# Semaphores set on POOL, an earlier program head, and the ffn r projection moved into the next period

### What does this kernel compute?

```
x = L0(x, ctx_2048, mask)    # grouped-query cross attention: q from x, k and v from ctx, softmax, projection, norm
x = L1(x, ctx_2048)          # recurrent block (RWKV), below
x = L2(x, ctx_2048, mask)    # multi-head cross attention with norms, then an MLP of 2048
x = L3(x, ctx_2048)          # recurrent block, other weights

# L0, the part that the change reorders
q = x @ Wq + bq;  k = ctx @ Wk + bk;  v = ctx @ Wv + bv

# recurrent block: s over the 100 tokens, 32 heads of 16
s = k_t v_t + w_t * s;  out_t = r_t (u k_t v_t + s)
x1 = x + (groupnorm(out) * g) @ Wo.T
xc = layernorm(x1);  sx2 = xc shifted by one token - xc
rr = sigmoid((xc + sx2 * ffn_maa_r) @ Wfr.T)
kk = square(relu((xc + sx2 * ffn_maa_k) @ Wfk.T))
y  = x1 + rr * (kk @ Wfv.T)
```

### Which lines change?

SP no longer sets the semaphores; POOL does, with the one for the first inputs last. Ahead of the other weights SP issues the query weights by themselves, and their landing is counted with the first quarter of x; the first queries wait for these alone. The keys of the first sequence are computed in bank 0 ahead of the last pair of queries, and POOL makes the masked queries after the first pair. In the recurrent block the first half of the ffn r projection goes from the end of a period to the start of the next one, behind the means and ahead of reduction 6. Its mixes are made ahead of step 14 instead of after it, its tanh follows it into the next period, and POOL's product of step 13 waits for VectorE's product of step 15 (`kv` 16). The diff, with its context cut:

```diff
@@ -87,7 +87,7 @@
 
         self.wide = [self.psum[:, 2 * i:2 * i + 2, 0:2 * N] for i in range(4)]
-        self.input_head = self.new_signal("input_head", 16)
+        self.input_head = self.new_signal("input_head", 32)
         self.input_rest = self.new_signal("input_rest", 48)
         self.constants = self.new_signal("constants", 16)
@@ -114,6 +114,9 @@
 
         waited = 0
+        if not after:
+            (a, b), spans = spans[0], spans[1:]
+            sp.dma_start(self.arena[:, a:b], source(a, b)).then_inc(self.input_head.sem, 16)
         for n, (a, b) in enumerate(spans):
             if after:
@@ -128,10 +131,12 @@
             self.load(sp, (1, 2, 3))
 
-    def lead(self, sp):
+    def lead(self, pool):
 
         for s in self.signals:
-            sp.sem_inc(s.sem, 1)
+            if s is not self.input_head:
+                pool.sem_inc(s.sem, 1)
+        pool.sem_inc(self.input_head.sem, 1)
 
     def wait_before(self, eng, after):
@@ -174,7 +179,6 @@
         def _(sp):
             core.load(sp, (0,))
-            core.lead(sp)
             for layer in stack:
                 layer.sync(sp)
@@ -187,6 +191,7 @@
         @block.gpsimd
         def _(pool):
+            core.lead(pool)
             for layer in stack:
                 layer.gpsimd(pool)
@@ -485,6 +490,13 @@
                     pe.wait_ge(m.n2.lnv.sem, m.n2.lnv.at(t, 1))
                 m.n1.pe_mean(pe, lambda c: X[:, c, ds(g + 1, N)], f)
+            if tail:
+                wait(pe, "ffn_mix", t, 8)
+                if rec:
+                    wait(pe, "mix_term", i, 20)
+                elif back:
+                    wait(pe, "bonus", b, 1)
+                project_half("fr", m.xr2, 0, 4, "ffn_r_sum")
             if back:
                 reduce(6, b)
@@ -629,13 +641,6 @@
                     wait(pe, "r", f, 1)
                 project_half("fk", m.xk2, 1, 3, "ffn_k_sum")
-
-                wait(pe, "ffn_mix", b, 8)
-                if front:
-                    wait(pe, "mix_term", f, 20)
-                elif rec:
-                    wait(pe, "bonus", i, 1)
-                project_half("fr", m.xr2, 0, 4, "ffn_r_sum")
 
         turns(pe, body)
@@ -837,12 +842,12 @@
                     wait(dve, "gate_sum", i, 2)
                 mix_term(4)
-
-            step(14)
             if back:
                 for c in range(C):
                     dve.scalar_tensor_tensor(seq(m.xr2)[:, c], seq(m.sx2)[:, c], vec("ffn_maa_r", c),
                                              m.xs2[:, c, :, 1:E], ALU.mult, ALU.add).then_inc(sem("ffn_mix"), 1)
+
+            step(14)
 
             step(15)
@@ -889,8 +894,10 @@
                 decay(i, 1)
             if tail:
-                wait(act, "ffn_r_sum", t, 2)
-                act.activation(half(m.thr, 1), full(5), ACT.Tanh, scale=0.5).then_inc(sem("ffn_tanh"), 1)
+                wait(act, "group_done", t)
+                for h in range(2):
+                    wait(act, "ffn_r_sum", t, h + 1)
+                    act.activation(half(m.thr, h), full(4 + h), ACT.Tanh, scale=0.5).then_inc(sem("ffn_tanh"), 1)
 
             start(3)
@@ -1029,9 +1036,6 @@
                     wait(act, "ffn_relu", b, h + 1)
                     act.activation(half(m.kk, h), half(m.ff, h), ACT.Square).then_inc(sem("ffn_squared"), 1)
-                wait(act, "ffn_r_sum", b, 1)
-                wait(act, "group_done", b)
-                act.activation(half(m.thr, 0), full(4), ACT.Tanh, scale=0.5).then_inc(sem("ffn_tanh"), 1)
 
         turns(act, body)
@@ -1060,6 +1064,8 @@
                     add_token(4)
                 if rec:
+                    if n == 13:
+                        wait(pool, "kv", i, 16)
                     pool.tensor_tensor(sv, sv, rb, ALU.mult).then_inc(sem("r_states"), 1)
 
@@ -1113,7 +1119,7 @@
         return vec[:, VN.index(n), c:c + 1]
 
-    weights = s("weights", 64)
+    weights = s("weights", 48 if after else 32)
     q_sum = s("q_sum", 2)
     q_ready = s("q_ready", 8)
@@ -1150,7 +1156,7 @@
     def sync(sp):
         n = C * D + 2 * C * KV
-        core.load_weights(sp, after, spans(start, start + n, 2) + spans(left, w_end, 2),
+        core.load_weights(sp, after, [(start, start + C * D), (start + C * D, start + n), (left, w_end)],
                           lambda a, b: dram[name + "_w"][:, a - start:b - start] if b <= start + n else
                           dram[name + "_w"][:, n + a - left:n + b - left], lambda k: weights.sem)
@@ -1175,7 +1181,7 @@
         if after:
             core.wait_before(pe, after)
-        pe.wait_ge(weights.sem, weights.at(1))
+            pe.wait_ge(weights.sem, weights.at(1))
 
         def queries(t, first):
@@ -1188,18 +1194,18 @@
         queries(0, True)
         core.wait_before(pe, after)
-        with pe.Fori(1, pairs) as t:
+        pe.wait_ge(weights.sem, weights.at(1))
+        with pe.Fori(1, pairs - 1) as t:
             queries(t, False)
-        pe.wait_ge(q_ready.sem, q_ready.at(pairs))
-
-        def keys(t, u, chunks):
+
+        def keys(t, u, chunks, at=6):
 
             if 0 in chunks:
                 pe.wait_ge(v_ready.sem, v_ready.at(t, 4 * u))
             for k in chunks:
-                mm = pe.matmul(bank[6][:, 0:S], Wk[:, k, :], ctxt[u % 2][:, k, :], start=k == 0, stop=k == C - 1)
+                mm = pe.matmul(bank[at][:, 0:S], Wk[:, k, :], ctxt[u % 2][:, k, :], start=k == 0, stop=k == C - 1)
             if C - 1 in chunks:
                 mm.then_inc(k_sum.sem, 1)
@@ -1293,7 +1299,9 @@
                 values(t, u, 0, first)
 
-        keys(0, 0, range(C))
+        keys(0, 0, range(C), 0)
+        queries(pairs - 1, False)
+        pe.wait_ge(q_ready.sem, q_ready.at(pairs))
         turns(pe, step)
         pe.wait_ge(attention_ready.sem, attention_ready.at(TURNS))
@@ -1442,9 +1450,9 @@
         act.wait_ge(weights.sem, weights.at(1))
 
-        def keys(t, u):
+        def keys(t, u, at=6):
             act.wait_ge(k_sum.sem, k_sum.at(t, u + 1))
-            act.activation(kT[u % 2], bank[6][:, 0:S], ACT.Identity, bias=vec_("bk", 0)).then_inc(k_ready.sem, 1)
+            act.activation(kT[u % 2], bank[at][:, 0:S], ACT.Identity, bias=vec_("bk", 0)).then_inc(k_ready.sem, 1)
 
         def step(t, q, first, last):
@@ -1487,7 +1495,7 @@
             copy(2)
 
-        keys(0, 0)
+        keys(0, 0, 0)
         act.wait_ge(zeroed.sem, zeroed.at(1))
         turns(act, step)
@@ -1503,7 +1511,7 @@
 
     def gpsimd(pool):
-        pool.wait_ge(q_ready.sem, q_ready.at(pairs))
+        pool.wait_ge(q_ready.sem, q_ready.at(1))
 
         def masked(t, u, first):
```

### What does the profiler show before the change?

One profiled execution on the slowest core, in us unless ns is written; L12 is line 12 of the kernel. 1 busy time (PEld: TensorE's weight loads), 2 busy tenths in 40 slices (PEclk: granted clock), 3 DMA queues, 4 the chain that ended last, 5 costly groups with the idle time before them and its releaser, 6 DMA issues.

```text
span 3216.0 us, 54227 instructions
## 1 busy us (share of the span) xinstructions
PE 2880.1 (90%) x18304; PEld 2244.7 (70%) x18304; DVE 1985.7 (62%) x4824; ACT 1361.0 (42%) x3457; POOL 664.9 (21%) x436
## 2 busy tenths in 40 slices
PE   6999998878999999689999998899987889999986
PEld 6555555866888887586545544799987768888866
DVE  2778777348899999523555555210100689999993
ACT  0888887522343333253444444321321233333332
POOL 0011010024444444200000000000000444444440
PEclk9999999978999999799999999899998889999998
DMA  2100100323333333200000000300002333332340
GB/s 102 35 25 31 33 31 3 124 63 93 83 88 88 87 83 93 79 26 19 20 19 27 18 28 1 144 1 0 0 0 85 85 94 86 88 88 83 87 115 19
DMA packets 96305, 182.76 MB, mean 57 GB/s; under 512 B 10138, under 2 KB 87514, under 8 KB 92862
## 3 DMA queue, kind: packets, MB, share of 16 engines
q1 hardware_dynamic: 96190, 181.27, 18.3%
HBM read 171.34 MB, written 9.90 MB: 56 GB/s over the span
## 4 chain that ended last, share of the span: by engine, by line
PE 64%; DVE 13%; issue 11%; ACT 8%; DMA 1%; POOL 1%; DVEq 0%; SPq 0%; ACTq 0%; POOLq 0%
PE psum L466 18%; PE psum L271 11%; PE psum L1812 5%; PE psum L1694 4%; PE psum L1259 3%; DVE psum L665 3%; PE psum L457 2%; ACT arena L1460 2%; ACT arena L2002 2%; PE psum L1749 2%; PE psum L1707 2%; PE psum L473 2%; PE psum L1271 2%; DVE arena L688 2%; PE psum L247 2%
## 5 line engine op out<-in xcount | busy, mean ns | idle before, releaser
L466 PE MATMUL psum<-arena 128*128 128x200 f32 x4096 | 785.9, 351 | 87.1 <-DVE arena L844 34.4
L466 PEld LDWEIGHTS psum<-arena 128*128 128x128 f32 x4096 | 733.6, 200 | 175.5 <-issue 110.2
L1063 POOL TENSOR_TENSOR arena<-arena 128x800 f32<-128x800 f32 x256 | 455.5, 1779 | 513.5 <-DVE psum L665 513.4
L680 DVE TENSOR_TENSOR_SCAN arena<-arena,psum 128x808 f32<-128x808 f32 x256 | 469.9, 1836 | 59.9 <-PE psum L457 47.2
L271 PE MATMUL psum<-arena 128*128 128x200 f32 (+1 forms) x2048 | 354.0, 335 | 21.7 <-DMA arena<-L_w 20.3
L271 PEld LDWEIGHTS psum<-arena 128*128 128x128 f32 x2048 | 351.2, 192 | 23.4 <-DMA arena<-L_w 20.3
L1460 ACT ACTIVATE arena<-arena 100x361 f32<-100x361 f32 x512 | 300.5, 590 | 76.9 <-DVE arena L1371 75.3
L1045 POOL TENSOR_TENSOR arena<-arena 128x800 f32<-128x800 f32 x80 | 140.4, 1755 | 856.0 <-DVE arena L688 695.9
L1371 DVE CUSTOM_DVE_ANT_0 arena<-psum,arena 100x361 f32<-100x361 f32 x512 | 254.0, 529 | 45.5 <-ACT arena L1460 37.9
L665 DVE TENSOR_TENSOR psum<-arena 128x808 f32<-128x808 f32 x256 | 262.5, 1025 | 4.6 <-DVE arena L680 0.5
L1259 PEld LDWEIGHTS psum<-arena 100*128 100x128 f32 x1536 | 145.9, 141 | 131.1 <-ACT arena L1472 60.3
(11 more groups left out here) (129 smaller groups left out, 4069.1 us busy)
## 6 DMA issues: line engine op xcount, KB each, us to landing
arena<-v_rows SPq DMA_DIRECT2D x512, 202.0 KB, 3.2
arena<-ctxT SPq DMA_DIRECT2D x32, 722.0 KB, 4.3
arena<-L_w SPq DMA_DIRECT2D x8, 1152.0 KB, 15.2
arena<-L_w SPq DMA_DIRECT2D x8, 1024.0 KB, 9.8
v_rows<-arena SPq DMA_DIRECT2D x32, 202.0 KB, 2.1
arena<-L_fc SPq DMA_DIRECT2D x4, 1024.0 KB, 7.8
arena<-L_pj SPq DMA_DIRECT2D x4, 1024.0 KB, 15.6
arena<-xT SPq DMA_DIRECT2D x4, 800.0 KB, 9.9
```

What stands on the lines that cost most here:

```text
L466: mm = pe.matmul(chunk(bank, j), m.W[n][:, k, c * P:(c + 1) * P], src[:, k, :], start=k == 0, stop=k == C - 1)
L680: dve.tensor_tensor_scan(m.ring[n % 4].rearrange("p j e -> p (j e)"), m.we[:, cc].rearrange("p j e -> p (j e)"), m.kv, 0.0, ALU.mult, ALU. ...
L1063: pool.tensor_tensor(sv, sv, rb, ALU.mult).then_inc(sem("r_states"), 1)
```

### How fast was the old version?

| what | value |
|---|---|
| median of 3 runs | 3214.15 us (3211.52 to 3218.05) |
| the profiled execution, its span | 3217.8 us, 3216.0 us |
| TensorE matmuls busy | 2880.1 us (90%) |
| VectorE, ScalarE, POOL busy | 62%, 42%, 21% |
| chain that ended last: TensorE, VectorE, issue, ScalarE | 64%, 13%, 11%, 8% |
| SP's first transfer issued (first quarter of x) | 0.75 us |
| granted clock, mean of the span | 0.95 |

### What did the forecast say?

In the recurrent layers the chain of waits was taken to run through TensorE for most of a period. From 3214 us, 13 us at the head and 28 us of waits for the mixes came off: 3173 us, range 3152 to 3194 us.

### What happened to the run time?

The kernel now needs 1.7% less time.

The new kernel took 3160.23 us in the median of 4 runs (3156.59 to 3164.47), the kernel before 3215.24 us beside it (3211.52 to 3218.05). The ratio is 0.9828, with a 95% interval of 0.9814 to 0.9841: 55 us less, 1.7%. The profiled execution of the new kernel has a span of 3158.0 us, against 3216.0.

A forecast was written before the change was run, and what follows sets the result against it.

The forecast's parts named there:

- 13 us at the head: Program head: query weights issued at about 1.5 us, queries starting near 10.5 us and scores following the last query save 13 us.
- 28 us in the recurrent layers: End of the recurrent periods: of TensorE's 34.4 us waiting for VectorE's mixes, about 28 us are saved, VectorE being nearly full.
- the wait for the mixes would go: Before the r projection: the mixes are ready before the means end and meet no POOL product; 34.4 us in 12 waits.
- the means, moved into the gap, would fill it: End of a period: the means fill TensorE's wait before the r projection; reduction some 2.8 to 4.4 us earlier.
- near 10.5 us: Head: queries start then, once query weights and first input quarter have landed and POOL has set the last semaphore.
- the 3.4 forecast: Head: with keys and masks done earlier, scores follow the last query, for about 3.4 us net of the keys' matmuls.
- The way to the slower side: VectorE's longer chain delays the reduction 1.4 us or more in 16 periods; with slow POOL about 3236 us; slower 0.04.

### Why the time came out at 3160 us

The forecast was 3173 us, from 13 us at the head and 28 us in the recurrent layers; the measured time is 13 us lower, and inside the range. By the rows the head gave less than forecast and the recurrent layers more, so two misses partly cancel.

**The main cause.** In the recurrent layers TensorE reached the ffn r projection before VectorE had made its four mixes, at the end of 12 of the 16 periods. The mixes came late because they stood behind step 14 of the recurrence on VectorE, and because they ran into a POOL product (2.95 us for the four instead of 1.43). Moving that one statement ahead of step 14, in the kernel before, gave 3177.2 us instead of 3213.3 (ratio 0.9882). With the early head alone the kernel took 3201.0 us; with the early head and the early mixes, and the projection where it was before, 3160.4 us, the time of the whole change. So the early mixes are worth 36 to 41 us, and the early head about 10. How much of the 36 to 41 us comes from the earlier place and how much from keeping clear of POOL, no run separates.

**That the wait for the mixes would go: right.** TensorE's 34.4 us of waits for them fell to none. The mixes no longer meet a POOL product: the longest took 422 ns instead of 1943.

**That the means, moved into the gap, would fill it: the wrong agent.** The forecast named two things: that TensorE's matmuls for the means of the next norm, now ahead of the r projection, fill the wait, and that the mixes are ready ahead of them. The second does all the work. With the projection put back to its old place and the early mixes kept, the kernel lost nothing (3160.4 against 3160.2 us). With the projection moved and the mixes left behind step 14, it gained 23.9 us over the early head alone and left 15.1 us of waits. The move is a partial substitute for the early mixes, and with them it adds nothing that can be measured.

**28 of the 34.4 us, since VectorE is nearly full: a size that was off.** The runs give 36 to 41 us. The traces give 45.6 us in the two stretches of seven periods, of which the kernel with the early head alone had 10.4 already, without an edit there. Two things were mis-sized. First, 6 us were taken off because VectorE was busy for 90%. Part of its idle time was itself due to the late mixes: its scans, the recurrence proper, waited 47.2 us for TensorE's reductions before and 23.8 us after. With the wait gone VectorE's work moved up too, and it is now busy for 93%. Second, the clock. In one period of the kernel before the granted clock was 1.00 up to the wait and 0.50, the 1.2 GHz level, in the first 2.16 us behind it. The Trainium skill, "TensorE: Matmul & The Clock Gate", section "What's actually happening", says that the throttled state is the default and activity releases it; the trace agrees, with 0.50 after 3.00 us of idle time. The forecast saw the slow projection of that period (4.39 us) but left it out of the 28 us. Behind 11 of the 12 waits the 16 matmuls took 4.35 to 5.70 us instead of 2.97, 18.7 us in all. Some 12 us of that came back elsewhere: behind waits of 1.1 us for POOL the new kernel has eight slow projections of 4.60 to 4.65 us in these stretches, where the kernel before had one. All 4096 matmuls of that source line together took 773.2 us instead of 785.9.

**13 us at the head: too much by the rows, which give 9.9.** The forecast let POOL set a semaphore as fast as SP. SP had needed 9.7 us for the list (1.47 to 11.21 us); POOL began at 0.71 us and was done at 13.27 us, so the queries started then and not near 10.5 us, though the query weights had landed 6.7 us after their issue at 1.53. The keys of the first sequence, now between the queries, cost 2.4 us there; the time from the last query to the scores fell from 6.4 to 1.6 us, in which the scores wait for VectorE's copy of that query. That leaves 2.4 us net instead of the 3.4 forecast. With the head alone the time fell by 12.5 us (7 to 15), of which its rows show 10.

**The way to the slower side: it did not come.** The forecast's other way was that POOL's product of step 13, held until VectorE's product of step 15 is done, delays the reduction. Taking that wait out gave 3162.4 against 3160.2 us. The wait only chooses which VectorE product meets POOL: that of the next step 0 (2.48 us) with it, that of step 15 (2.41 us) without it, against 1.00 us alone. So the meeting with POOL has moved rather than gone: the mixes took 22.8 us in all instead of 41.0, and all VectorE products together 280.1 us instead of 262.5, about 1.1 us more a period. In the period looked at the longer product starts the scan of step 0 at 983.79 us, 1.0 us after its reduction was done. All four kernels with early mixes have it (279.7 to 280.1 us), so what it costs of the gain stays open.

### What carries over to other kernels?

Look first for the producer of a late wait on the engine that made it: here one statement, moved ahead of a step of 3 us of its own engine, gave nearly all that the recurrent layers gained, while reordering the waiting engine gave only part and nothing on top. Price a short idle gap of TensorE with the slower clock behind it as well as the gap itself, and look at the other gaps too, since the slow stretch can turn up behind one of them. An engine that shows 90% busy may still be the follower; its waits tell, not its share.

### What did the runs show of the hardware?

- Stages with the same instructions differ by up to 4 us along with the granted clock. Filling the pipeline took 80.30 us at 0.80 and 76.60 at 0.83 in layer 1, and 76.50 at 0.83 and 80.30 at 0.79 in layer 3; the output projection took 34.70 us at 0.90 and 31.90 at 1.00. A difference of that size between two traces needs no edit.
- The same wait does not always bring the slow clock. Behind the 12 waits for the mixes (1.82 to 3.01 us) 11 projections ran slow in the kernel before; with the early head alone 4 of 12 did. Behind a wait of 1.14 us for POOL the new kernel's clock fell from 1.00 to 0.52 in the next 1.5 us, and the projection took 4.65 us.
- Setting the same list of semaphores took SP 9.7 us and POOL some 12.5 us.
- A mix on VectorE took 1.94 us instead of 0.42 when a POOL product was running, and the product into PSUM 2.48 instead of 1.00; a scan with one input in PSUM took 1.84 us beside a POOL product and 1.83 without one. The Trainium skill, "SBUF — State Buffer", section "Who interferes with whom", says that a VectorE instruction with two SBUF inputs contends with a POOL instruction that reads SBUF, and one with at most one, outside the two-port modes, does not; these rows agree.
